# The last tile of a graph layer in four lots of 512 columns, its last lot transposed part by part, and the last two roots from a ScalarE estimate

## The edit

The lots of tile 63 go from two of 1024 columns to four of 512. The first three are transposed two parts at a time, the fourth one part at a time. On VectorE the row statistics of block 14 and the moments of tile 60 move from behind lot 0 of tile 62 to behind its lot 1; the shift of block 14 and the moments of tile 61 come behind lot 0 of tile 63, and the moments of tile 62 ahead of lot 3 of tile 63. The root of tiles 62 and 63 starts from a ScalarE activation and takes two Newton steps. GpSimd's code is the same, but it now issues 24 pieces where it issued 16.

```diff
-    LOTS = {TILES - 2: (1024, 1024), TILES - 1: (1024, 1024)}
+    LOTS = {TILES - 2: (1024, 1024), TILES - 1: (512, 512, 512, 512)}
...
-    STEPS = 3
-    MAGIC = 0x5F3759DF - (1 << 31)
+    STEPS = 2
...
+        def subs(n, k):
+
+            return 1 if (n, k) == (TILES - 1, len(LOTS[n]) - 1) else TURN // LOTS[n][k]
...
-                lot_turns[n, k] = max(lot_turns.values(), default=0) + SPT * width // TURN
+                lot_turns[n, k] = max(lot_turns.values(), default=0) + SPT // subs(n, k)
...
+            def tile_guess(t):
+                act.wait_ge(late_moments_ready, t + 1)
+                if t > POOLED:
+
+                    act.wait_ge(late_normed_ready, t - POOLED)
+                nc.scalar.activation(root[0][:, :], late_moments[:, t, 1:2], ACT.Abs_reciprocal_sqrt,
+                                     bias=eps[:, 0:1]).then_inc(guess_ready, 1)
...
                 elif b == LAST and t == 2:
                     tile_apply(1)
+                if b == LAST and t >= POOLED:
+                    tile_guess(t)
...
-                nc.vector.tensor_scalar(late_var[:, t:t + 1], late_moments[:, t, 1:2], EPS, None, ALU.add)
-                nc.vector.tensor_scalar(half_var[:, :], late_moments[:, t, 1:2], EPS, 0.5,
+                nc.vector.tensor_scalar(half_var[:, t - POOLED:t - POOLED + 1], late_moments[:, t, 1:2], EPS, -0.5,
                                         ALU.add, ALU.mult).then_inc(late_var_ready, 1)
                 dve.wait_ge(late_var_ready, t - POOLED + 1)
-                nc.vector.tensor_scalar(halved[:, :], late_var[:, t:t + 1].bitcast(int32), 1, None,
-                                        ALU.logical_shift_right).then_inc(root_ready, 1)
-                dve.wait_ge(root_ready, done + 1)
-                nc.vector.tensor_scalar(root[0][:, :].bitcast(int32), halved[:, :], -1, MAGIC,
-                                        ALU.mult, ALU.add).then_inc(root_ready, 1)
+                dve.wait_ge(guess_ready, t - POOLED + 1)
...
-                    subs = TURN // width
-                    for s in range(0, SPT, subs):
-                        for landed in lot_landed[n, k][s:s + subs]:
+                    for s in range(0, SPT, subs(n, k)):
+                        for landed in lot_landed[n, k][s:s + subs(n, k)]:
                             dve.wait_ge(landed, 16)
-                        turn(lot[:, s:s + subs, :].rearrange("p s (c r) -> p s c r", r=SQ)).then_inc(lot_turned, 1)
-                    if (n, k) == (END, 0):
+                        turn(lot[:, s:s + subs(n, k), :].rearrange("p s (c r) -> p s c r", r=SQ)).then_inc(lot_turned, 1)
+                    if (n, k) == (END, 1):
                         row_stats(LAST - 1)
                         tile_moments(0)
-                    elif (n, k) == (END, 1):
+                    elif (n, k) == (END + 1, 0):
                         row_shift(LAST - 1)
-                    elif (n, k) == (END + 1, 0):
                         tile_moments(1)
-            tile_moments(2)
+                    elif (n, k) == (END + 1, 2):
+                        tile_moments(2)
             tile_rstd(2)
```

More of the change, by code:

```diff
@@ L18, in gnn_residual_layernorm @@
     uint32 = mybir.dt.uint32
-    int32 = mybir.dt.int32
     ENG = mybir.EngineType
@@ L93, in gnn_residual_layernorm @@
         var_eps = sb("var_eps", [P, 2, TPB])
-        half_var = sb("half_var", [P, 1])
-        halved = sb("halved", [P, 1], int32)
-        root = [sb(f"root{i}", [P, 1]) for i in range(STEPS + 1)]
+        half_var = sb("half_var", [P, TPB - POOLED])
+        root = [sb(f"root{i}", [P, 1]) for i in range(STEPS)]
         slope = sb("slope", [P, 1])
@@ L146, in gnn_residual_layernorm @@
         late_applied = sem("late_applied")
+        guess_ready = sem("guess_ready")
         root_ready = sem("root_ready")
@@ L438, in tile_rstd @@
             def tile_rstd(t):
-                done = (t - POOLED) * (STEPS * 2 + 2)
+                done = (t - POOLED) * STEPS * 2
                 dve.wait_ge(late_moments_ready, t + 1)
-                nc.vector.tensor_scalar(late_var[:, t:t + 1], late_moments[:, t, 1:2], EPS, None, ALU.add)
-                nc.vector.tensor_scalar(half_var[:, :], late_moments[:, t, 1:2], EPS, 0.5,
+                nc.vector.tensor_scalar(half_var[:, t - POOLED:t - POOLED + 1], late_moments[:, t, 1:2], EPS, -0.5,
@@ L452, in tile_rstd @@
                 for i in range(STEPS):
-                    dve.wait_ge(root_ready, done + 2 + 2 * i)
-                    nc.vector.tensor_scalar(slope[:, :], root[i][:, :], root[i][:, 0:1], half_var[:, 0:1],
+                    if i > 0:
+                        dve.wait_ge(root_ready, done + 2 * i)
+                    nc.vector.tensor_scalar(slope[:, :], root[i][:, :], root[i][:, 0:1],
+                                            half_var[:, t - POOLED:t - POOLED + 1],
                                             ALU.mult, ALU.mult).then_inc(root_ready, 1)
-                    dve.wait_ge(root_ready, done + 3 + 2 * i)
+                    dve.wait_ge(root_ready, done + 1 + 2 * i)
@@ L457, in tile_rstd @@
                     to = late_rstd[:, t:t + 1] if i == STEPS - 1 else root[i + 1][:, :]
                     nc.vector.tensor_scalar(to, slope[:, :], 1.5, root[i][:, 0:1],
-                                            ALU.subtract, ALU.mult).then_inc(root_ready, 1)
+                                            ALU.add, ALU.mult).then_inc(root_ready, 1)
             def tile_apply(t):
-                dve.wait_ge(root_ready, (t - POOLED + 1) * (STEPS * 2 + 2))
+                dve.wait_ge(root_ready, (t - POOLED + 1) * STEPS * 2)
```

## The program it belongs to

```python
h = x @ W                      # x: 8192 x 64, W: 64 x 64
out = adj @ h + b              # adj: 8192 x 8192, fp32
y = x + out
result = (y - mean(y)) / sqrt(var(y) + 1e-5)   # over the 64 columns
```

## Where the time went without the edit

| what | us |
|---|---|
| time, median of three runs | 667.33 (666.96 to 668.46) |
| the profiled execution's own time | 666.95 |
| its span | 665.2 |
| VectorE busy | 606.2 (91%) |
| TensorE busy (matmul) | 556.1 (84%) |
| GpSimd busy | 275.3 (41%) |
| DMA | 273.07 MB at 411 GB/s |
| four transposes of 128x1024 (one lot) | 4.6 |
| moments of one late tile on VectorE, both instructions with the gap | 0.45 |
| from the last normalised tile (663.2) to the end of the span | 2.0 |

### One profiled run, no edit

How to read it: one execution, slowest core, us unless ns; L and a number is a source line. 1 busy time by engine, 2 the same in 40 slices (tenths; PEclk the granted TensorE clock), 3 DMA queues, 4 the chain that set the end, 5 groups by cost and what they waited for, 6 DMA issues and landing times.

```text
span 665.2 us, 11691 instructions
## 1 busy us (share of the span) xinstructions
PE 556.1 (84%) x5184; PEld 421.3 (63%) x5184; DVE 606.2 (91%) x429; ACT 75.9 (11%) x205; POOL 275.3 (41%) x336
## 2 busy tenths in 40 slices
PE   4698688898788798788898878898888899799896
PEld 4587566566555476555575556565655566589896
DVE  2899999998999999999999999999999999999997
ACT  3400000001010100101001010100101001011120
POOL 7604443325443334542335442434533435437610
PEclk9989888998889989889988979988889979899898
DMA  8999999999999999999999999999999999999991
GB/s 350 424 422 420 420 421 420 421 420 422 422 420 423 422 423 421 424 422 422 421 422 423 421 423 423 423 421 423 422 422 422 421 424 422 423 419 420 418 407 67
DMA packets 41164, 273.07 MB, mean 411 GB/s; under 512 B 5296, under 2 KB 7216, under 8 KB 9264
## 3 DMA queue, kind: packets, MB, share of 16 engines
q0 software_dynamic: 38016, 268.45, 97.0%
q1 hardware_dynamic: 2880, 4.20, 1.8%
q10 hardware_dynamic: 240, 0.03, 0.0%
HBM read 270.57 MB, written 2.10 MB: 410 GB/s over the span
## 4 chain that ended last, share of the span: by engine, by line
DMA 41%; PE 38%; POOL 9%; DVE 8%; issue 4%; ACT 0%; POOLq 0%; DVEq 0%; ACTq 0%
DMA ring<-in_adj_dram,quarter 41%; PE acc L326 33%; POOL ring L509 9%; DVE ring L467 7%; PE acc L331 3%; PE rows_ps L346 1%; PE acc L339 1%; POOL quarter L503 0%; DVE slope L454 0%; ACT sum_t L279 0%; DVE stats L416 0%; DVE late_moments L436 0%; DVE late_stats L434 0%; DVE root L458 0%; PE late_ps L352 0%
## 5 line engine op out<-in xcount | busy, mean ns | idle before, releaser
L467 DVE STREAM_TRANSPOSE ring<-ring 128x2048 f32<-128x2048 f32 (+1 forms) x264 | 587.9, 2238 | 52.7 <-DMA ring<-in_adj_dram,quarter 49.9
L326 PE MATMUL acc<-ring,h 128*64 128x256 f32 x3584 | 451.6, 403 | 89.6 <-DVE ring L467 89.6
L326 PEld LDWEIGHTS acc<-ring,h 128*64 128x64 f32 x3584 | 310.4, 145 | 203.6 <-DVE ring L467 96.9
L509 POOL DMA_INDIRECT ring<-in_adj_dram,quarter x248 | 234.5, 945 | 347.8 <-PE acc L326 280.6
L331 PE MATMUL acc<-ring,h 128*64 128x128 f32 x1024 | 62.4, 278 | 3.8 <-DVE ring L467 2.7
L331 PEld LDWEIGHTS acc<-ring,h 128*64 128x64 f32 x1024 | 59.1, 140 | 5.1 <-issue 2.9
L263 ACT ACTIVATE sum_t<-acc,bias_col 128x256 f32<-128x256 f32 x22 | 10.4, 474 | 243.6 <-PE acc L326 243.6
L233 ACT COPY rows_sb<-rows_ps 128x128 f32<-128x128 f32 x30 | 8.0, 266 | 215.9 <-PE rows_ps L346 215.9
L339 PEld LDWEIGHTS acc<-x_t,ident 128*64 128x64 f32 x256 | 26.7, 178 | 7.1 <-issue 6.9
L339 PE MATMUL acc<-x_t,ident 128*64 (+1 forms) x256 | 27.3, 265 | 0.0
L346 PEld LDWEIGHTS rows_ps<-fold,half_sum 128*128 128x128 f32 x120 | 15.6, 190 | 10.7 <-issue 10.7
(11 more groups left out here) (43 smaller groups left out, 47.7 us busy)
## 6 DMA issues: line engine op xcount, KB each, us to landing
ring<-in_adj_dram,quarter POOLq DMA_INDIRECT x248, 17.6
ring<-in_x_dram SPq DMA_DIRECT2D x1, 2048.0 KB, 8.3
out_dram<-normed SPq DMA_DIRECT2D x15, 128.0 KB, 7.0
ring<-in_adj_dram,piece POOLq DMA_INDIRECT x16, 26.2
out_dram<-late_normed SPq DMA_DIRECT2D x4, 32.0 KB, 2.0
w<-in_L_gnn_W_dram ACTq DMA_DIRECT2D x2, 16.0 KB, 6.4
bias_col<-in_L_gnn_b_dram ACTq DMA_DIRECT2D x1, 0.2 KB
```

The source lines that it names most:

```text
L326: return nc.tensor.matmul(bank(2 * i)[e * F:(e + 1) * F, 0:2 * P], h[:, chunk, :], rows, start=(chunk < 2), stop=(chunk >= CHUNKS - 2))
L467: return nc.vector.transpose(at, at)
L509: pool.indirect_dma_start(ring[:, s, n % RING, :], None, adj_quarters, bass.IndirectOffsetOnAxis(ap=quarter[:, j:j + 1], axis=0),).then_in ...
```

## Timing with the edit

The edit hardly moved the run time (+0.2%).

| | median us | ratio to the kernel before (95% interval) |
|---|---|---|
| kernel before, 22 runs | 666.88 (666.63 to 668.46) | |
| changed kernel, 22 runs | 668.05 (667.78 to 669.35) | 1.002 (1.0013 to 1.0026) |

The change makes the kernel 1.17 us slower: small, but the interval leaves no change out. The profiled execution of the changed kernel took 668.92 us with a span of 667.1 us, against 666.95 and 665.2 us before; it is one of the longer runs, 1.97 us above the profiled run before, and the traces account for that difference.

The account below looks back on a forecast made before the run. VectorE's transposes were taken to set the pace at the end. Terms 4.0 + 0.45 - 1.26 - 1.87 - 0.86 gave +0.46 us, likeliest time 667.8 us, no measurable change; range 665.2 to 669.0 us.

Parts of the forecast that it names:

- GpSimd is pushed back by 10.0 us, and VectorE must wait: Sixteen narrower pieces instead of eight move block 13's root on GpSimd from 628.16 to about 638.2 us; VectorE's shift waits.
- The stall costs 4.0 us: VectorE's shift of block 13, at 634.18 us before, waits 4.0 us for GpSimd, and nothing behind it can pass.
- 1.26 us of wait are saved, 0.45 us of moments are added: On VectorE, moving row statistics behind the next lot saves 1.26 us; tile 62's moments ahead of the last lot add 0.45.
- Narrow lots save 1.87 us of matmuls behind the last transpose: With lots of 512, half of the last tile's 3.74 us of matmuls after the last transpose go, 1.87 us.
- The late statistics delay ScalarE's eviction of tile 62, so that TensorE has hardly any slack in the last lots: ScalarE evicts tile 62 later, leaving TensorE hardly any slack in the last lots; nothing charged beyond rounding up.
- The shorter root saves 0.86 us: In the closing root, one Newton step less (0.56 us) and a ScalarE activation as start save together 0.86 us.
- A table load on the closing chain could make it slower: A function-table load in ScalarE's estimate on the closing chain would be the way to slower; slower had chance 0.22.
- At the end the transposes on VectorE set the pace; without the wait the end would come 3.5 us earlier, at 663.8 us: If the shift didn't wait, VectorE would keep its schedule and the end come 3.5 us earlier, 663.8 us; faster 0.18.

## Looking back

### Why the prediction was right, and where it was wrong

The main cause of the outcome is a wait of VectorE for GpSimd. Cutting the last tile into four lots makes GpSimd issue 24 pieces where it issued 16. A piece costs about 1.25 us of GpSimd's time whether its rows have 1024 or 512 columns, and the root of block 13 stands behind the last piece in GpSimd's list. In the traces it ended at 639.51 instead of 628.16 us. VectorE's list has the shift that needs this root ahead of all transposes of the last two tiles, and so VectorE idled for 4.97 us. With only the root moved back ahead of the eight extra pieces, the changed kernel took 665.55 instead of 668.05 us; with only a delay of 9.82 us put on GpSimd ahead of that root, the old kernel took 669.92 instead of 666.87 us. The stall is thus shown both by taking it away and by adding it alone.

Point by point:

- **GpSimd is pushed back by 10.0 us, and VectorE must wait.** Right: the eight pieces took 10.06 us.
- **The stall costs 4.0 us.** Somewhat low. In the profiled execution the shift started 5.37 us later, because the series of issues also began 1.22 us later than in the profile before (TensorE's clock had stayed low for longer ahead of it; the numbers stand in the last section). In the kernel before, the root was ready 6.0 us ahead of its use and such a difference vanished; now it reaches the end of the kernel. This is the mis-sized term of the sum; the saved wait, the narrow lots and the shorter root came within 0.12 us of their forecasts. The median (668.05 us) lies 0.87 us under the profiled execution (668.92 us), so the stall must be smaller in most runs; no trace of such a run exists.
- **1.26 us of wait are saved, 0.45 us of moments are added.** Right: -0.85 us against -0.81.
- **Narrow lots save 1.87 us of matmuls behind the last transpose.** Right as a term of this sum: 3.74 to 1.99 us. It holds only because the stall had made VectorE late, so that TensorE was waiting for transposes.
- **The late statistics delay ScalarE's eviction of tile 62, so that TensorE has hardly any slack in the last lots.** Right: TensorE waited 0.52 us for that eviction and was then only 0.57 us ahead of the last transpose, so nothing had to be charged.
- **The shorter root saves 0.86 us.** Nearly: 0.78 us in the trace, and 0.76 us measured by the old kernel with the new root alone, 666.11 against 666.87 us.
- **A table load on the closing chain could make it slower.** It did not come there. The load took 1.28 us and ran while ScalarE waited. The Trainium skill, page "ScalarE: Activation LUTs", section "What ACT_TABLE_LOAD costs", gives about 1283 ns for the load; the trace agrees.
- **At the end the transposes on VectorE set the pace; without the wait the end would come 3.5 us earlier, at 663.8 us.** Wrong, and this is the step that failed. With the stall taken out the gain was 1.32 us, 665.55 against 666.87 us. In the kernel before, TensorE was busy for 24.63 of the 24.76 us from the first matmul of tile 61 to the last of tile 63, so that half a tile's matmuls behind the last transpose were not a tail of waiting but backlog. In the kernel without the stall TensorE was busy for 24.34 of 24.36 us and ended at 658.70, against 659.16 us before. Nor did VectorE come as early as forecast: its transposes were to end 0.81 us earlier than before, at 654.57 us, and ended at 655.80, with waits of 0.29 and 0.54 us for narrow pieces. TensorE's later end hid that. The chain of waits of the old kernel had named VectorE because it follows the last releaser; a second engine with next to no idle time stood right behind it.

So the forecast had the right reason for a kernel that gains nothing, while its account of what the whole change was worth without the stall was too high by 2.2 us (3.5 against 1.32). That 667.8 us lies so near the measured 668.05 us is in part luck: it was added to 667.33 us, the median of three runs, and over 22 runs the kernel before took 666.88 us. From there the sum of +0.46 us gives 667.3 us; the measured change was +1.17 us, and it was measurable. The Trainium skill, page "Perfetto Trace Analysis", section "DMA Optimizations", says that splitting DMAs into smaller chunks may let some start sooner and the task end sooner, if the DMA engines are generally idle. Here the condition didn't hold: the DMA row of the profile before stands at 9 tenths in every slice from the second to the last but one of its 40. TensorE, busy with earlier tiles, couldn't use the lots any sooner, and the price lay in the issues.

### What to carry to other kernels

When a transfer is cut into more pieces, count the issues on the engine that makes them, and look at what stands behind the last issue in that engine's list: here a root of 1.3 us held up the transposes. Put small results that another engine needs early ahead of bulk issues whose data is wanted late.

Before crediting a change with a shorter tail, add up the busy time of the next engine over the whole stretch, not only the chain's last link. An engine that was busy for 24.63 of 24.76 us had little to give back: the same stretch took 24.36 us without the stall.

### What the runs showed of the hardware that was not expected

- The issue of an indirect DMA for 128 rows took 0.945 us on GpSimd for rows of 2048 and of 1024 columns and 0.95 us for rows of 512, each with 0.30 us behind it: its price goes by the number of issues and not by the bytes.
- The series of issues began 1.22 us later in the changed kernel's profiled execution than in that of before, and the traces show TensorE's clock behind it. The same 29 matmuls, each time shortly behind 4.5 us of idle time, took 5.47 us instead of 4.17. Between 576 and 578 us the granted clock was 0.50 of full speed in the changed kernel, the lower of its two levels (1.2 GHz), and 0.89 on the mean in the kernel before, where the higher level (2.4 GHz) was back within that stretch. GpSimd's last wait for TensorE ahead of the series ended at 592.12 instead of 590.88 us. In the kernel with the root moved back, whose code is that of the changed kernel up to there, TensorE had idled only 1.73 us ahead of these matmuls, the granted clock was 1.00, they took 3.62 us, and the series began at 605.93 us.

Timeline and windows view of TensorE (stretch, length, busy us and instructions, granted clock, DMA share, GB/s), kernel before:

```profile
575.35 4.17 PE L326 MATMUL acc<-ring,h 128*64 128x256 f32 x29
...
576.00:578.00 2.00, 2.00 (x19) 0.89 1.02 426
```

Changed kernel:

```profile
575.28 5.47 PE L339 MATMUL acc<-ring,h 128*64 128x256 f32 x29
...
576.00:578.00 2.00, 2.00 (x12) 0.50 1.01 422
```

- The 22 times of the changed kernel fall into two groups, 15 from 667.78 to 668.27 and 7 from 668.73 to 669.35 us; the 11 of the kernel with the root moved back lie within 0.56 us. The profiled execution belongs to the upper group, and its 1.22 us are about the distance of the groups. That the start of the series is what parts them is only argued: a single execution of the changed kernel has a trace, and the mean granted clocks of the two groups overlap (0.931 to 0.934 and 0.929 to 0.932).
